# A residual stream on 128 partitions, and a softplus series shared between ScalarE and GpSimd

**Trace summary.** How to read it: one execution, slowest core, us unless ns; L and a number is a source line. 1 busy time by engine, 2 the same in 40 slices (tenths; PEclk the granted TensorE clock), 3 DMA queues, 4 the chain that set the end, 5 groups by cost and what they waited for, 6 DMA issues and landing times. The chain is left out here.

```text
span 4456.2 us, 41406 instructions
## 1 busy us (share of the span) xinstructions
PE 3790.4 (85%) x9552; PEld 1432.0 (32%) x9552; DVE 3905.1 (88%) x2854; ACT 2378.0 (53%) x2820; POOL 3268.5 (73%) x1794
## 2 busy tenths in 40 slices
PE   3999999987688888888888888888888888886888
PEld 1333333332233333333333333333333333332222
DVE  3999999993599999999999999999999999996655
ACT  2334433323566565666565665655666655563655
POOL 3888888883488888888888888888888888884000
PEclk8999999996799999999999999999999999998999
DMA  4454445542344444444444444444444444442332
GB/s 134 163 167 160 167 162 170 171 153 58 102 155 160 154 156 158 154 160 158 154 155 157 152 162 156 159 150 161 151 161 156 158 153 157 155 154 99 116 130 91
DMA packets 235046, 663.02 MB, mean 149 GB/s; under 512 B 53136, under 2 KB 71312, under 8 KB 234864
## 3 DMA queue, kind: packets, MB, share of 16 engines
q1 hardware_dynamic: 234992, 662.39, 44.6%
HBM read 620.69 MB, written 22.74 MB: 144 GB/s over the span
## 5 line engine op out<-in xcount | busy, mean ns | idle before, releaser
L573 POOL TENSOR_TENSOR prod<-hst,c_sb 128x1024 f32<-128x1024 f32 x1024 | 2407.6, 2355 | 636.2 <-DVE hst L1344 377.6
L1344 DVE TENSOR_TENSOR_SCAN hst<-dA,psum 128x1024 f32<-128x1024 f32 x1024 | 2340.6, 2286 | 89.1 <-DVE psum L1333 27.9
L1049 PE MATMUL psum<-prod,ident 128*128 128x512 f32 x4096 | 1988.7, 609 | 3.2 <-POOL prod L573 3.1
L1333 DVE TENSOR_TENSOR psum<-dtu,psum 128x1024 f32<-128x1024 f32 x1024 | 1240.5, 1211 | 112.8 <-PE psum L1039 112.6
L1049 PEld LDWEIGHTS psum<-prod,ident 128*128 128x128 f32 x4096 | 793.4, 195 | 676.2 <-issue 525.4
L721 ACT ACTIVATE dA<-dt,wpost 128x1024 f32<-128x1024 f32 x768 | 872.8, 1143 | 181.6 <-DVE hst L1344 171.5
L1039 PE MATMUL psum<-bcp,select 128*128 128x512 bf16 x2048 | 629.8, 390 | 307.9 <-DVE hst L1344 282.0
L1076 PE MATMUL psum<-xin,wpre 128*128 128x512 f32 (+1 forms) x960 | 519.2, 651 | 165.9 <-POOL xin L583 135.0
L1039 PEld LDWEIGHTS psum<-bcp,select 128*128 128x128 bf16 x2048 | 146.6, 98 | 1076.1 <-DVE hst L1344 837.2
L767 ACT ACTIVATE raw<-psum 128x512 f32<-128x512 f32 x128 | 76.3, 596 | 644.9 <-PE psum L1076 644.1
L1076 PEld LDWEIGHTS psum<-xin,wpre 128*128 128x128 f32 (+1 forms) x960 | 179.0, 201 | 478.0 <-issue 440.1
(11 more groups left out here) (155 smaller groups left out, 2680.7 us busy)
## 6 DMA issues: line engine op xcount, KB each, us to landing
c_sb<-bc_rows SPq DMA_DIRECT2D x1024, 512.0 KB, 3.7
gbc<-gate_rows SPq DMA_DIRECT2D x64, 512.0 KB, 7.3
xin<-xin SPq DMA_DIRECT2D x64, 255.8 KB, 2.9
wpre<-wall_dram_m SPq DMA_DIRECT2D x48, 322.0 KB, 4.8
bc_rows<-rows SPq DMA_DIRECT2D x64, 128.0 KB, 3.9
wpre<-wall_dram_m SPq DMA_DIRECT2D x16, 386.0 KB, 4.2
b_parts<-b_parts SPq DMA_DIRECT2D x64, 96.0 KB, 3.7
bcp<-b_parts SPq DMA_DIRECT2D x64, 96.0 KB, 3.2
```

The costliest lines, as they stand in the source:

```text
L573: nc.gpsimd.tensor_tensor(prod[g_par(s)][:], hst[s % 4][:], c_sb[s % 4][:], ALU.mult).then_inc(ph.prod, 1)
L1049: i = nc.tensor.matmul(ypsum[:, h, :], ident[:], prod[g_par(s)][:, h * HL:(h + 1) * HL], start=(s == 0), stop=(s == NS - 1))
L1333: nc.vector.tensor_tensor(bbc_flat[g_par(s)], dtu[q.par][:], bbc_flat[g_par(s)], ALU.mult).then_inc(ph.dbu, 1)
L1344: nc.vector.tensor_tensor_scan(hst[s % 4][:], dA[s % 4 if m1_kind else q.par][:], bbc_flat[g_par(s)], 0.0, ALU.mult, ALU.add).then_inc(ph. ...
```

**Starting point.**

- median of the runs: 4459.34 us
- profiled execution: 4457.95 us
- its span: 4456.2 us
- PE busy: 3790.4 us (85%)
- DVE busy: 3905.1 us (88%)
- ACT busy: 2378.0 us (53%)
- POOL busy: 3268.5 us (73%)
- scan, DVE L1344: 1024 of 2286 ns
- multiplication, DVE L1333: 1024 of 1211 ns
- product with C, POOL L573: 1024 of 2355 ns, idle before 636.2 us
- decay, ACT L721: 768 of 1143 ns

**Reference program.**

```python
residual = hidden + residual
x = rmsnorm(residual)                    # 64 channels
u, z = split(x @ in_w)                   # 128 channels each
uc = silu(conv4(u) + cb)
dt_r, Bm, Cm = split(uc @ xp_w)
dt = softplus(dt_r @ dt_w + dt_b)
h_t = exp(dt_t * A) * h_(t-1) + (dt_t * u_t) * B_t     # 16 states per channel
y_t = sum over states of h_t * C_t, plus u * D
hidden = (y * silu(z)) @ out_w
```

**Modification.** R, its scale, the output projection and the middle and last stages are laid out as 128 partitions (64 channels, two halves of the image) by 512 columns. The block input is scaled into a staging tile (m1) or taken from R (m2) and copied to both partition halves of `xin` by four DMAs per item, issued in slot 13 of the item two before. The mean of squares of m1 is taken for both halves by one product, in slot 4 instead of 11 and 12. Projections alternate between `pbank` and `qbank`. In softplus the series is built in SBUF: ScalarE squares and adds the constant, GpSimd multiplies with e, the logarithm goes to `qbank`, and VectorE takes the minimum of the two, in slots 10 and 11.

```diff
-        R = sb("R", [C, TOK])
+        R = sb("R", [P, B * HL])
         ident = sb("ident", [P, P])
         select = sb("select", [P, NS, P], BF16)
-        mean_c = sb("mean_c", [P, P])
-        cst = sb("cst", [P, 4])
+        mean_c = sb("mean_c", [P, C])
+        mean_bd = sb("mean_bd", [P, P])
+        cst = sb("cst", [P, 5])
         eps_c, one_c, half_b, eps2_c = cst[:, 0:1], cst[:, 1:2], cst[:, 2:3], cst[:, 3:4]
+        rest_c = cst[:, 4:5]
...
-            rstd, bcx = rows[0:C, :], rows[C:C + 2 * NS, :]
-            tmp = sb("tmp", [P, L], to=st)
+            bcx = rows[C:C + 2 * NS, :]
+            rstd = sb("rstd", [P, HL], to=st)
+            grstd = sb("grstd", [P, HL], to=st)
+            stage = sb("stage", [P, HL], to=st)
+            tmp = sb("tmp", [P, HL], to=st)
             y1 = sb("y1", [P, L], to=st)
             logs = sb("logs", [P, L], to=st)
-            projd = sb("projd", [C, L], to=st)
+            projd = sb("projd", [P, HL], to=st)
...
+        banks = (pbank, qbank)
...
-            def shift(ph, m):
-
-                sp.wait_ge(ph.xp, m.n + 1)
-                sp.dma_start(xp[m.par][C:P, 5:4 + L], xp[m.par][0:C, 4:3 + L]).then_inc((ph.shift0, ph.shift1)[m.par], 16)
+            def block_rows(ph, m):
+
+                sem = (ph.shift0, ph.shift1)[m.par]
+                if ph.kind == "m1":
+                    sp.wait_ge(ph.xp, m.n + 1)
+                    src = stage
+                else:
+                    sp.wait_ge(ph.res, m.n + 1)
+                    src = image_of(R, m)
+                wait(sp, ph.pre_mm, ph.pre_uses * ((m + -2).n + 1))
+                carry_wait(sp, passed)
+                for h in range(2):
+                    for g in range(2):
+                        o = 4 + g + h * HL
+                        sp.dma_start(xp[m.par][g * C:(g + 1) * C, o:o + HL], src[h * C:(h + 1) * C, :]).then_inc(sem, 16)
...
+                        if s == 13 and left > 1:
+                            block_rows(ph, q + 2)
...
-                    wait(pool, ph.pre_mm, ph.pre_uses * ((m + -2).n + 1))
-                    dst = xp[m.par][0:C, 4:4 + L]
-                    src = R[:, bass.ds(m.image * L, L)]
-                    pool.wait_ge(ph.res, m.n + 1)
-                    if ph.kind == "m1":
-                        pool.wait_ge(ph.rstd, m.n + 1)
-                        nc.gpsimd.tensor_tensor(dst, src, rstd, ALU.mult).then_inc(ph.xp, 1)
-                    else:
-                        carry_wait(pool, passed)
-                        nc.gpsimd.tensor_copy(dst, src).then_inc(ph.xp, 1)
+                    pool.wait_ge(ph.rstd, m.n + 1)
+                    before = m + -1
+                    wait(pool, (ph.shift0, ph.shift1)[1 - m.par], 64 * (before.half + 1))
+                    nc.gpsimd.tensor_tensor(stage[:], image_of(R, m), rstd[:], ALU.mult).then_inc(ph.xp, 1)
...
+                def cubic(m, h):
+
+                    cols = slice(h * HL, (h + 1) * HL)
+                    pool.wait_ge(ph.poly_in, 4 * m.n + 2 * h + 2)
+                    nc.gpsimd.tensor_tensor(absx[:, cols], absx[:, cols], expx[:, cols], ALU.mult).then_inc(ph.cubic, 1)
+
                 def step(m, h):
 
                     cols = slice(h * HL, (h + 1) * HL)
-                    pool.wait_ge(ph.poly, 4 * m.n + 2 * h + 2)
+                    pool.wait_ge(ph.poly, 2 * m.n + h + 1)
...
+                cubic_slots = (8, 9)
...
+                    if s == 5:
+                        act.wait_ge(ph.m_mm, m.n + 1)
+                        wait(act, ph.xp, m.n)
+                        nc.scalar.activation(rstd[:], pbank, ACT.Ln, bias=eps_c).then_inc(ph.m_ev, 1)
+                    if s == 6:
+                        act.wait_ge(ph.m_ev, m.n + 1)
+                        nc.scalar.activation(rstd[:], rstd[:], ACT.Exp, scale=-0.5).then_inc(ph.rstd, 1)
...
-                        cols = slice((s - 8) * HL, (s - 7) * HL)
-                        act.wait_ge(ph.pre_ev, U * m.n + dt_use + s - 7)
+                        h = s - 8
+                        cols = slice(h * HL, (h + 1) * HL)
+                        act.wait_ge(ph.pre_ev, U * m.n + s - 1)
                         nc.scalar.activation(expx[:, cols], absx[:, cols], ACT.Exp, scale=-1.0).then_inc(ph.ex, 1)
-                        if s == 8:
-                            wait(act, ph.poly, 4 * (m.n - 1) + 4)
-                            act.wait_ge(ph.ex, 2 * m.n + 1)
-                            nc.scalar.activation(qbank, expx[:, cols], ACT.Square, bias=half_b).then_inc(ph.poly_in, 1)
+                        act.wait_ge(ph.ex, 2 * m.n + h + 1)
+                        nc.scalar.activation(absx[:, cols], expx[:, cols], ACT.Square, bias=half_b, scale=SERIES).then_inc(ph.poly_in, 1)
+                        act.wait_ge(ph.poly_in, 4 * m.n + 2 * h + 1)
+                        nc.scalar.activation(absx[:, cols], absx[:, cols], ACT.Identity, bias=rest_c).then_inc(ph.poly_in, 1)
                     if s in (10, 11):
                         h = s - 10
                         cols = slice(h * HL, (h + 1) * HL)
                         act.wait_ge(ph.ex, 2 * m.n + h + 1)
-                        wait(act, ph.dt, 2 * m.n)
-                        nc.scalar.activation(logs[:, cols], expx[:, cols], ACT.Ln, bias=one_c).then_inc(ph.ln, 1)
-                        if s == 11:
-                            act.wait_ge(ph.poly, 4 * m.n + 2)
-                            nc.scalar.activation(qbank, expx[:, cols], ACT.Square, bias=half_b).then_inc(ph.poly_in, 1)
+                        act.wait_ge(ph.pre_ev, U * (m.n + 1))
+                        wait(act, ph.poly, 2 * m.n + h)
+                        nc.scalar.activation(qbank, expx[:, cols], ACT.Ln, bias=one_c).then_inc(ph.ln, 1)
...
+                    def x_halves(o):
+
+                        proj(0, banks[m_first], [w[0:C, o:o + DI]], [x[0:C, 4:4 + HL]])
+                        proj(1, banks[1 - m_first], [w[C:P, o:o + DI]], [x[C:P, 5 + HL:5 + L]])
+
+                    if s == 0:
+                        pe.wait_ge((ph.wpre0, ph.wpre1)[m.par], 16 * (m.half + 1))
+                        pe.wait_ge((ph.shift0, ph.shift1)[m.par], 64 * (m.half + 1))
+                        wait(pe, ph.pre_ev, U * m.n)
+                        if post_before is not None:
+                            pe.wait_ge(ph.post_ev, post_before + up)
+                        if m1_kind:
+                            pe.wait_ge(ph.m_ev, 2 if post_before is None else m.n + 1)
+                        wait(pe, ph.poly, 2 * m.n)
+                        m_first = 0
+                        x_halves(W_Z)
...
+                def block_scale(m, pre_count):
+
+                    pe.wait_ge(ph.sq, m.n + 1)
+                    wait(pe, ph.pre_ev, pre_count)
+                    wait(pe, ph.m_ev, m.n)
+                    nc.tensor.matmul(pbank, mean_bd[:], tmp[:], start=True, stop=True).then_inc(ph.m_mm, 1)
...
+                    def pair_out(lhsT, rhs):
                         wait(pe, ph.pre_ev, pre_before)
-                        pe.wait_ge(ph.post_ev, up + V * m.n + use)
-
-                    if not m1_kind and s in (9, 10):
+                        for h in range(2):
+                            i = nc.tensor.matmul(pbank[h * C:(h + 1) * C, :], lhsT, rhs[:, h * HL:(h + 1) * HL], start=True, stop=True)
+                        i.then_inc(ph.post_mm, 1)
...
-                def step_size(m, j):
-
-                    h, j = divmod(j, 2)
+                def log_part(m, h):
+
                     cols = slice(h * HL, (h + 1) * HL)
-                    ex, ln = expx[:, cols], logs[:, cols]
-                    if j == 0:
-                        dve.wait_ge(ph.ex, 2 * m.n + h + 1)
-                        dve.wait_ge(ph.poly_in, 2 * m.n + h + 1)
-                        nc.vector.scalar_tensor_tensor(out=qbank, in0=qbank, scalar=REST, in1=ex, op0=ALU.add, op1=ALU.mult).then_inc(ph.poly, 1)
-                    if j == 1:
-                        dve.wait_ge(ph.poly, 4 * m.n + 2 * h + 1)
-                        dve.wait_ge(ph.ln, 2 * m.n + h + 1)
-                        nc.vector.scalar_tensor_tensor(out=ln, in0=qbank, scalar=1.0 / 3.0, in1=ln, op0=ALU.mult, op1=ALU.min).then_inc(ph.poly, 1)
-
-                mid_steps = {11: 1, 12: 3}
-                end_steps = {10: 0, 11: 2}
+                    dve.wait_ge(ph.cubic, 2 * m.n + h + 1)
+                    dve.wait_ge(ph.ln, 2 * m.n + h + 1)
+                    wait(dve, ph.dt, 2 * m.n)
+                    nc.vector.tensor_tensor(logs[:, cols], absx[:, cols], qbank, ALU.min).then_inc(ph.poly, 1)
+
+                log_slots = (10, 11)
```

More of the change, by code:

```diff
@@ L163, in build @@
             small1 = sb("small1", [P, 3, N_M1], to=st)
[L164 to L167, removed]
+            pair = sb("pair", [P, P], to=st)
+            stats = sb("stats", [P, B, 1, 6], to=st)
+            mv = sb("mv", [P, B, 2], to=st)
+            gn = sb("gn", [P, 4, B], to=st)
```

(128 more changed lines are left out.)

200 lines of the change are left out of this document (83 added, 117 removed).

**Outcome.** Run time went down by 2.6%.

The changed kernel takes 4341.86 us (median of four runs, 4340.91 to 4342.77) against 4458.66 us of the kernel before on the same chips: ratio 0.9739, 95% interval 0.9722 to 0.9756. It is 117 us faster; 57 us were forecast.

What follows compares the result with a forecast made beforehand. The prediction took VectorE to bound both scan stages. From 4459 us it took 80 (softplus passes), 75 (waits for TensorE) and 30 (outer stages) and added 128 (logarithm wait), giving 4402 us, range 4330 to 4460.

Steps and rivals of the forecast that it cites:

- VectorE bounds the scan stages: Both scan stages: scan, multiplication and four softplus passes follow almost without a gap, so each VectorE pass or wait is time.
- Two of four softplus passes go, 80 us: VectorE's softplus passes at L1355 and L1359 become one minimum per half; half of 86.3 + 87.5 us goes, counted as 80.
- A new wait of 2.0 us per item for the logarithm, 128 us: Softplus: ScalarE's added square and addition delay the logarithm VectorE wants; about 2.0 us per item, 128 us for 64 items.
- The waits for TensorE shrink by 75 of 112.8 us: VectorE's waits before L1333, mostly first slots of an item: earlier block input copy and two banks save 75 of 112.8 us.
- The middle, the start and the end, 30 us: Middle stage, first statistics and last stage: passes get shorter on 128 partitions, saving 30 us together.
- The row chosen for the forecast: Middle stage: GpSimd's 18.7 us with 45.9 us of waiting become shorter on 128 partitions, part of the 30 us.
- GpSimd stays off the path: GpSimd's two extra products are paid by its halved block passes; with 636 us idle it should stay off the path.
- 4274 us for a logarithm in time: Whole kernel: the sum would be 4274 us if the logarithm came in time; part of the wait was expected to stay.

**Why the prediction was right in direction and too small.**

**VectorE bounds the scan stages: right.** An item is one image in one layer, with 16 slots, one for each state; m2 is the stage of the two Mamba-2 layers and m1 that of the six Mamba-1 layers. In the slots that hold nothing else, a multiplication (1.21 us) and a scan (2.29 us) follow each other every 3.50 us in m1, before and after.

**Two of four softplus passes go, 80 us: nearly right.** With the minimum one slot later, where it waits for nothing, the kernel took 4209.05 us; with the four old passes in its place 4274.17 us. The two passes were worth 65 us, a little under the 80.

**A new wait of 2.0 us per item for the logarithm, 128 us: right, and it is what the series cost.** The profile after has 125.6 us before the minimum, 1.98 us in the item shown. ScalarE was given a square and an addition per half before the logarithm. Its chain from the first eviction of the step size to the end of the logarithm grew from 7.9 to 10.2 us, and VectorE came for it in slot 10. The minimum began at 2524.75, just after the logarithm ended at 2524.66; GpSimd's product had ended at 2521.98. A shift of the minimum by one slot took the wait away whole and 133 us with it. With the new series the changed kernel took 68 us more than with the old one (4341.86 against 4274.17 us).

**The waits for TensorE shrink by 75 of 112.8 us: mis-sized.** They went altogether: 0.3 us are left. The first five slots of an m1 item fell from 20.04 to 17.79 us, about 104 us in all. The forecast left a part because it held two causes possible, the late block input and the single bank. With all projections in one bank again, the steady items kept every slot's time and the kernel took 4357.77 us, 16 us more, all of it ahead of the two stages. With the input made late again and two banks it took 4679.82 us. So the waits began with the late input, and not with the bank. TensorE takes its instructions in order: its wait for the input in slot 0 stood before the rows of B that VectorE needed next.

What made the wait dear was that TensorE's granted clock fell along with it. Two items of the kernel before that follow each other show it. In the first, TensorE waits 2.90 us for the input, and VectorE then waits for TensorE:

```profile
2504.10 2.06 PE L1076 MATMUL psum<-xin,wpre 64*128 64x512 f32 x2 [2.90 <-POOL xin L583]
...
2506.92 3.48 PE L1049 MATMUL psum<-prod,ident 128*128 128x512 f32 x4
2507.16 1.23 DVE L1333 TENSOR_TENSOR psum<-dtu,psum 128x1024 f32<-128x1024 f32 x1 [1.17 <-PE psum L1039]
```

In the next one TensorE waits 2.83 us, and VectorE does not wait:

```profile
2565.70 1.09 PE L1076 MATMUL psum<-xin,wpre 64*128 64x512 f32 x2 [2.83 <-POOL xin L583]
...
2567.16 1.88 PE L1049 MATMUL psum<-prod,ident 128*128 128x512 f32 x4
2567.61 1.21 DVE L1333 TENSOR_TENSOR psum<-dtu,psum 128x1024 f32<-128x1024 f32 x1
```

The stretches behind the two waits (width in us, then busy us of PE, PEld, which is TensorE's weight load, DVE, ACT and POOL, granted clock, DMA share, GB/s), the first item and then the next:

```profile
2504.00:2508.00 4.00, 3.90 (x6) 1.53 (x7) 2.83 (x2) 1.72 (x3) 2.06 (x1) 0.50 0.67 198
2508.00:2512.00 4.00, 4.00 (x8) 1.18 (x8) 2.68 (x2) 2.32 (x4) 1.42 (x1) 0.73 0.59 213
2512.00:2520.00 8.00, 8.00 (x22) 3.45 (x22) 7.28 (x5) 5.84 (x7) 7.06 (x4) 1.00 0.36 131
```

```profile
2565.00:2569.00 4.00, 3.30 (x9) 1.20 (x9) 3.63 (x3) 2.09 (x3) 2.67 (x2) 1.00 0.63 177
2569.00:2573.00 4.00, 4.00 (x11) 1.63 (x11) 3.90 (x3) 3.95 (x5) 2.70 (x2) 1.00 0.84 247
```

Where the clock stands at 0.50 (1.2 of 2.4 GHz), the four sums of a slot take 3.48 us; at full clock they take 1.88 us. The same holds for the whole stage. In each of its 46 inner items TensorE waited for the input, 2.84 us on average. In 11 of them the clock stayed at 1.00, and the first five slots took 18.1 us, only 0.3 us more than after the change. In the other 35 it fell to 0.50 during or behind the wait, and they took 19.8 us (11 items) or 21.0 us (24 items, in which it stayed low for longer). A fall alone is cheap too: with the input early and the minimum one slot later, the clock fell in slots 0 and 1 of 13 inner items, and their first five slots took 18.0 us. So the late input alone cost 0.3 us and the slow clock alone 0.2 us, and where both met they cost 2.0 to 3.2 us. That is about 1.9 of the 2.25 us per item, and the forecast did not have it. In the changed kernel the clock is 1.00 in these slots of every one of these items:

```profile
2428.00:2434.00 6.00, 5.30 (x14) 1.85 (x14) 5.62 (x4) 2.58 (x4) 4.77 (x3) 1.00 0.49 171
2434.00:2440.00 6.00, 5.55 (x15) 2.54 (x17) 5.72 (x5) 4.67 (x6) 4.35 (x2) 1.00 0.72 230
```

The Trainium skill, in "TensorE: Matmul & The Clock Gate", section "HAM oscillation — how this bites in real kernels", describes a kernel whose waits for a transfer let the clock fall before each group of products. The trace agrees where the clock fell, with 0.50 and then 0.73 behind a wait for GpSimd's write; here it fell behind 35 of 46 such waits and not behind each.

**The middle, the start and the end, 30 us: mis-sized.** They gave 68.8 us, 54.5 of them between m2 and m1. Of these, 30.9 us are the middle stage itself (64.7 to 33.8 us), 17.0 us the preparation of the first m1 item (58.8 to 41.8 us) and 6.6 us the end of the last m2 item. The second bank, which the forecast counted among the waits for TensorE, has 16 us of the 68.8, by the run with one bank. In the middle stage the forecast halved GpSimd's pass (2.34 to 1.26 us); the stage was bound by TensorE. One image of the middle stage before, on the timeline:

```profile
1068.62 3.62 PE L1188 MATMUL psum<-msq,mean_c 64*128 64x512 f32 x4
1068.87 1.21 DVE L1393 TENSOR_TENSOR xc<-x1img,psum 64x1024 f32<-64x1024 f32 x1 [4.47 <-PE psum L1182]
...
1072.04 3.62 PE L1182 MATMUL psum<-x1img,mean_c 64*128 64x512 f32 x4
```

and after:

```profile
1070.67 1.12 PE L1196 MATMUL psum<-msq,mean_bd 128*128 128x512 f32 x2 [1.95 <-ACT msq L944]
1071.22 0.63 ACT L951 ACTIVATE mrs<-mrs 128x512 f32<-128x512 f32 x1
1071.63 1.02 PE L1192 MATMUL psum<-x1img,mean_bd 128*128 128x512 f32 x2
```

Busy time and granted clock over this stage, before and then after:

```profile
1054.00:1095.00 41.00, 41.00 (x49) 15.95 (x48) 12.05 (x11) 19.44 (x19) 11.72 (x5) 0.50 0.27 70
```

```profile
1054.00:1080.00 26.00, 17.89 (x32) 6.04 (x30) 10.92 (x14) 13.62 (x23) 8.01 (x7) 0.88 0.38 131
```

TensorE was busy 41.00 of 41 us at clock 0.50, with two means of four instructions for each image, one image every 6.8 us (1062.04, 1068.87, 1075.69). On 128 partitions a mean is two instructions. TensorE now has gaps, its clock came up to 0.88 in most of the stage, and what VectorE waits for there is the transfer of the input image (30.7 us in all, 19.6 of them ahead of the first image). The row chosen for the forecast was of an engine that did not bound the stage. The Trainium skill ("Trainium Kernel Development and Optimization", section "Best Practices") tells to always tile to 128 partitions; the traces agree, with VectorE's subtraction at 1212 ns on 64 by 1024 and 679 ns on 128 by 512, and half the instructions on TensorE.

**GpSimd stays off the path: right for this kernel, by its layout.** It had two extra products per item. In the changed kernel its product of the series ended 2.8 us before its use. The new series alone in the old layout took 4611.76 us, 154 us more than before: there GpSimd came about 1 us later to the block input, the clock fell behind TensorE's wait in all 46 inner items of m1 instead of 35, and VectorE's waits for TensorE grew from 89.0 to 152.5 us in the m1 stretch.

**The main cause.** The change is faster because the block input comes early, so that TensorE no longer waits for it and then runs its queue at half clock at the head of the m1 items (about 104 us), and because the outer stretches became shorter with the residual stream on 128 partitions and the second bank (68.8 us). With the old series put back into the changed kernel these parts alone bring 4457.91 us down to 4274.17 us. The new series gives back 68 us of that, through a wait of 2.0 us per item for the logarithm. The forecast had the direction and the new wait, and was 60 us short because it took too little for the waits for TensorE (75 us for about 104) and for the outer stretches (30 us for 68.8). With the measured sizes its sum is 4459 - 65 - 104 - 69 + 128 = 4349 us, beside 4341.86 measured. It had also said 4274 us for a logarithm in time, with part of the wait staying in every case; with the minimum one slot later the wait went whole and the kernel took 4209.05 us, 65 us below, by the same two terms.

**What to carry to other kernels.**

Look at the granted clock behind each wait of TensorE: here a wait of 2.8 us made the head of an item 0.3 us longer where the clock held and up to 3.2 us longer where it fell, and the busiest engine paid. Moving the producer ahead was worth far more (about 104 us) than a second buffer for the projections (16 us). When work moves from the bound engine to an idle one, the length of the chain there decides: add up its activations from first input to last output, and place the use behind that; one slot of 3.5 us turned a loss of 68 us into a gain of 65 us. For a stage outside the main loop, first find the engine that is busy all through it, and its clock.

**What the runs showed of the hardware that had not been expected.**

- TensorE busy without a gap by the profile (41.00 of 41 us, instructions of 64 by 512) and yet at a granted clock of 0.50 for the whole of the middle stage before; with instructions of 128 by 512 and 17.89 of 26 us busy it had 0.88. The runs don't tell whether the shape, the gaps or the work before brought it up.
- Waits of about the same length (2.4 to 2.9 us) in the same place were followed by a clock of 1.00 in 11 items and of 0.50 in 35, in a pattern that repeats every four items. The trace does not tell what decides between them.
- With the input made late again TensorE's wait was 6.35 us in the item looked at, and this is what followed:

```profile
2588.00:2592.00 4.00, 1.77 (x4) 0.51 (x4) 0.09 (x1) 0.00 (x0) 0.00 (x0) 0.62 0.95 242
2592.00:2596.00 4.00, 4.00 (x8) 1.63 (x7) 2.50 (x2) 2.15 (x3) 0.00 (x0) 0.53 0.43 170
2596.00:2616.00 20.00, 19.15 (x51) 8.39 (x50) 18.08 (x11) 16.19 (x18) 16.43 (x7) 1.00 0.40 131
```
